# The proj middle and the first proj group change PSUM banks in a recurrent-plus-FFN layer

### Which function is being tuned?

```python
xn = layernorm(x)                                # x: (16, 4096, 1024), float32
# recurrent branch
k, v, r = (mix(xn, shift(xn)) @ W.T for W in (Wk, Wv, Wr))
s = (sigmoid(r) * wkv(k, v)) @ Wo.T              # wkv: a scan along time
# FFN branch, weights quantized to 8 bits, LoRA of rank 16 on both layers
hid = gelu(xn @ q(W_fc).T + b_fc + 2 * (xn @ A_fc.T) @ B_fc.T)           # 1024 -> 4096
ffn = hid @ q(W_proj).T + b_proj + 2 * (hid @ A_proj.T) @ B_proj.T       # 4096 -> 1024
y = x + s * silu(ffn)
```

### What does the change do?

Within each chunk the proj middle takes the bank that the first proj group had, and the first proj group takes the bank that the proj middle had. The waits of `open_a` follow: the first proj group (42) now waits for use 37 to be emptied instead of 38, the proj middle (41) for use 38 instead of 37, and the fourth proj group (45), whose bank the first one now holds, for use 42 instead of 41. The order in which ScalarE empties the uses, and the order of TensorE's work, are the same.

```diff
         def bank_a(n):
+
+            n = n + {41: 1, 42: -1}.get(n % A_LEN, 0)
             return PA[:, (n % 4) * 512:(n % 4 + 1) * 512]
...
                 def open_a(n):
                     if n >= 4:
-                        e.wait_ge(a_A, n - 3)
+
+                        e.wait_ge(a_A, n - 3 + {41: 1, 42: -1, 45: 1}.get(n % A_LEN, 0))
                     return bank_a(n)
```

### What did one profiled run look like?

The page is one execution under the profiler, slowest core; times in us unless marked ns, Lnnn a source line. Parts: engine busy times, 40 slices in busy tenths (PEclk is TensorE's granted clock), DMA queues, the critical chain, the costliest instruction groups (busy, mean ns, idle before and its releaser), DMA issues.

```text
span 3077.9 us, 42600 instructions; the slowest of 8 cores (3064.4 to 3077.9 us)
## 1 busy us (share of the span) xinstructions
PE 2818.0 (92%) x13606; PEld 1244.8 (40%) x13606; DVE 1967.1 (64%) x2791; ACT 1399.9 (45%) x1830; POOL 53.9 (2%) x81
## 2 busy tenths in 40 slices
PE   0017899999999999999999999999999999999999
PEld 0003344444444444444444444444444444444444
DVE  5567648667584856758484866758485775748382
ACT  0444417264462716355371726446271635537171
POOL 0013100000000000000000000000000000000000
PEclk9999999999999999999999999999999999999999
DMA  8848835353444625353453535344452535344341
GB/s 256 257 127 154 174 98 152 96 162 93 141 132 116 166 81 161 93 154 100 134 147 101 152 92 161 92 142 129 117 164 84 161 93 155 96 138 130 103 124 45
DMA packets 267933, 405.40 MB, mean 132 GB/s; under 512 B 97858, under 2 KB 97987, under 8 KB 267332
## 3 DMA queue, kind: packets, MB, share of 16 engines
q1 hardware_dynamic: 261700, 387.20, 44.0%
q0 software_dynamic: 6016, 15.48, 3.7%
HBM read 360.33 MB, written 48.23 MB: 133 GB/s over the span
## 4 chain that ended last, share of the span: by engine, by line
PE 67%; DVE 13%; issue 6%; DMA 5%; SPq 4%; ACT 3%; POOL 1%; DVEq 1%; ACTq 0%; POOLq 0%
PE PA L316 27%; PE PA L297 16%; PE PV L352 7%; PE PA L256 7%; PE PK L256 4%; PE PV L256 3%; DVE ext L509 2%; DMA ring<-wfc_s 2%; DVE ext L536 2%; SPq L861 1%; SPq L855 1%; SPq L881 1%; DVE den L531 1%; DMA stg<-w_wfc 1%; DVE xr L533 1%
## 5 line engine op out<-in xcount | busy, mean ns | idle before, releaser
L297 PE MATMUL PA<-xn_ct,ring 128*128 128x512 bf16 x4096 | 914.1, 381 | 30.9 <-DMA ring<-wfc_s 29.9
L316 PE MATMUL PA<-wpj,h 128*128 128x512 bf16 x4096 | 905.1, 379 | 8.5 <-ACT h L741 8.5
L297 PEld LDWEIGHTS PA<-xn_ct,ring 128*128 128x128 bf16 x4096 | 400.9, 98 | 524.7 <-issue 50.5
L316 PEld LDWEIGHTS PA<-wpj,h 128*128 128x128 bf16 x4096 | 398.4, 98 | 498.1 <-issue 21.8
L699 ACT ACTIVATE gt<-PA,scl 128x512 f32<-128x512 f32 x128 | 86.3, 687 | 785.4 <-PE PA L325 751.5
L741 ACT ACTIVATE h<-PA,vec,scl 128x512 bf16<-128x512 f32 x512 | 356.7, 777 | 1.6
L509 DVE TENSOR_TENSOR_SCAN ext<-vw,ext,PK 128x512 f32<-128x512 f32 x128 | 164.0, 1281 | 299.9 <-PE PK L256 279.5
L741 ACT ACT_TABLE_LOAD x128 | 164.2, 1283 | 283.9 <-PE PA L303 283.1
L564 DVE TENSOR_TENSOR gt<-gt,PV 128x512 f32<-128x512 f32 x128 | 87.8, 686 | 274.4 <-PE PV L352 211.8
L256 PE MATMUL PA<-xr,ring 128*128 128x512 bf16 x1024 | 226.5, 382 | 23.4 <-DVE xr L468 23.4
L256 PE MATMUL PK<-xk,ring 128*128 128x512 bf16 x1024 | 243.3, 380 | 0.6 <-DMA ring<-w_wk 0.6
(11 more groups left out here) (97 smaller groups left out, 2343.3 us busy)
## 6 DMA issues: line engine op xcount, KB each, us to landing
ring<-wfc_s SPq DMA_DIRECT2D x512, 256.0 KB, 2.8
xld<-xd SPq DMA_DIRECT2D x64, 512.0 KB, 5.7
xres<-xd SPq DMA_DIRECT2D x128, 256.0 KB, 3.2
y<-xres SPq DMA_DIRECT2D x128, 256.0 KB, 3.3
ring<-wr_s SPq DMA_DIRECT2D x120, 256.0 KB, 7.4
ring<-wk_s SPq DMA_DIRECT2D x120, 256.0 KB, 2.7
ring<-wv_s SPq DMA_DIRECT2D x120, 256.0 KB, 2.7
stg<-w_wfc SPq DMA_DIRECT2D x8, 2048.0 KB, 27.7
```

Of the source, the lines that this page charges most:

```text
L297: t = e.matmul(p, w[:, cb * 128:(cb + 1) * 128], xn_ct[:, o:o + 512], start=(cb == 0), stop=False)
L316: e.matmul(p, h[:, fb * 512 + tb * 128:fb * 512 + (tb + 1) * 128], wpj[:, o:o + 512], start=(fb == 0), stop=False)
```

### How long did it take before?

| | before |
|---|---|
| median of three runs | 3076.72 us |
| the profiled execution's own time | 3079.46 us |
| span of its slowest core (6) | 3077.9 us |
| spans of the 8 cores | 3064.4 to 3077.9 us |
| TensorE matmul busy | 2818.0 us, 92% |
| VectorE busy | 1967.1 us, 64% |
| ScalarE busy | 1399.9 us, 45% |
| granted TensorE clock, by core | 0.992 to 0.996 |
| chain that ended last, by engine | TensorE 67%, VectorE 13%, issue 6%, DMA 5%, ScalarE 3% |

### What happened to the run time?

New time over old: 0.9974, so close to no change.

Over 20 runs of each the change takes 3071.26 us against 3078.23 us for the kernel before (medians). The ratio, which leaves disturbed runs out, is 0.9974, with a 95% interval of 0.9967 to 0.9982: about 8.0 us gained.

A forecast was written before the change was run, and what follows sets the result against it. The prediction took TensorE, busy for 92% of the span, to bound the kernel; 7.5 us of recorded waits plus up to 2.2 us hidden by records gave 7.5 to 9.7 us, so 3068.0 us, range 3063.5 to 3073.0 us.

The forecast's parts named there:

- The recorded wait: At the first proj group's opening: one Gelu pass less, waits of 8.5 us in 14 chunks capped at 0.70 us each, 7.5 us gained.
- The part that the records hide: At the same opening: the last value matmul's record overlaps the next start, 14 times 0.16 us, 2.2 us more at best.
- That the gain lasts: At the next chunk's wkv part: it starts when TensorE delivers the key product, so VectorE moves forward too; no separate size.
- The rival of the prediction: At the first output group: too little slack after VectorE's last wkv product moves the 0.6 us there; 3076.7 us, within 0.2% 0.19.

### Why was the prediction right?

**The main cause.** The first proj group of each chunk needs a free bank, and with the change it takes the one that ScalarE empties first of the last four instead of the second. That removes one Gelu pass from TensorE's wait: the recorded waits at this place fell from 8.5 us in 14 chunks to 0.9 us in 3, and the stretch from the first proj group of chunk 1 to that of chunk 15 went from 2457.35 to 2448.99 us. With the new banks kept and only the wait put back to the second pass, the kernel took 0.9992 of the time before (0.9982 to 1.0002) and that stretch 2458.23 us; the change itself, run on the same chip, took 0.9971 (0.9959 to 0.9983). So it is the wait, not the banks. With the wait put at the third and the fourth pass the stretch took 2467.21 and 2478.22 us.

**The time.** Forecast were 3068.0 us against 3076.72 us, 8.7 us less. Measured were 3071.26 us over 20 runs, inside the stated range of 3063.5 to 3073.0 us; the ratio of 0.9974 makes it 8.0 us less.

**The recorded wait.** The step was: one Gelu pass is worth 0.70 us (four take 2.79 us), waits up to that size go entirely, longer ones keep the rest, together 7.5 us of 8.5. The traces show 8.5 - 0.9 = 7.6 us, and what is left sits in the three chunks that had waited longest before (0.89 to 1.19 us). The Gelu pass as the unit was shown in the other direction too: waiting for the third and the fourth pass cost 0.66 and 0.68 us more in chunk 4.

**The part that the records hide.** The step was: up to 2.2 us more, since the record of a matmul (0.38 us) reaches over the start of the next (0.22 us later), so a wait counted from the record's end is too short. Counted from the start of the last value product to the start of the first proj matmul, the 16 openings add up to 38.38 us before and 29.41 us after on the slowest cores. That is 8.97 us less, so about 1.4 us came from there, not 2.2; this term was sized too large, though called a best case. A wait that is gone gives back its hidden part, and eleven of the 14 are gone; one that is only cut keeps it (in the longest one left, 0.58 us by the starts is 0.42 us by the records). The Trainium skill's page "Perfetto Trace Analysis", section "Tensor Engine Instruction (MATMUL, LD_WEIGHTS)", says that the end of such a record is a model and not an observation; the rows here agree, with a record of 1.89 us for a product whose successor starts after 1.73 us.

**That the gain lasts.** The step was: VectorE begins the next chunk's scan when TensorE delivers the key product, so it moves forward with TensorE. VectorE's waits from 500 us on (total us, times, longest us) show it. Before:

```profile
DVE ext L509 <- PE PK L256: 259.8, 13, 23.0
```

After:

```profile
DVE ext L512 <- PE PK L259: 259.8, 13, 23.0
```

VectorE waits for the key product as long as before, to a tenth of a microsecond: it has not become the limit. The rival of the prediction, that the first output group would wait for VectorE's last wkv product instead, needed the slack between the two, 1.54 us in the chunk at 1420 us, to be used up; it shrank to 1.02 us there and was not. The other chunks show the same, with less to spare: over chunks 1 to 14 the slack was 1.15 to 1.53 us before and is 0.50 to 1.03 us after on the slowest cores, less by what the opening gained. It is smallest in chunk 13 (after, core 3):

```profile
2658.11 0.69 DVE L556 TENSOR_TENSOR sr<-num,sr 128x512 bf16<-128x512 f32 x1 [0.17 <-DVE num L552]
...
2659.30 3.62 PE L355 MATMUL PV<-wo,sr 128*128 128x512 bf16 x16
```

VectorE is done at 2658.80 and TensorE begins 0.50 us later. From 500 us on TensorE has no wait for this product on any core, before or after. So the rival did not come about, but a further gain of one Gelu pass (0.70 us) at the opening would, as an estimate from these rows, meet it in that chunk.

The fourth proj group, which now waits for the first gate pass, shows no wait: that pass ended some 10 us before the group began.

**Less than the sum.** From chunk 1 to chunk 15 the gain is 8.4 us of the 9.0 us that the openings gained; the 0.5 us that chunk 1 itself gained lies ahead of that stretch and cannot be told from the start-up. On core 3, the slowest after the change, TensorE stands still there once, 1.30 us at 431 us, until VectorE frees a bank of the output products; the kernel before has such a wait on other cores (0.65 us on core 1), so it is not shown to come from the change. The rest was not given back. The Trainium skill's "Perfetto Trace Analysis", section "Optimization Strategy", reads the same gap repeated on the engine that should be saturated as a possible lack of SBUF or PSUM for the next tile. This trace agrees, with a gap in 14 of 16 chunks that was a bank not yet free; here the order in which banks are handed on was enough, and no memory was added.

### What carries over to other kernels?

Where results rotate through a few banks and one engine computes two of them in another order than they are numbered, let the one computed first take the bank that is emptied first; it costs no instruction and no memory. Price it by one pass of the emptying engine per occurrence, capped by the wait that the bottleneck engine has there, and count that wait from start to start, since the records of pipelined matmuls hide part of it. Then see whether the engine that feeds the next stage still waits for the bottleneck as long as before: if so, the gain stays.

### What did the runs show of the hardware that was not expected?

**A longer wait can cost clock, but does not each time.** With the banks of the change and the first proj group's wait put at the fourth Gelu pass, TensorE stood still for 2.46 us in chunk 8 on core 7, and the proj group behind it took 8.75 us instead of 7.07 us. The timeline, and then the busy time and granted clock (the column after POOL) of that group's stretch and the next:

```profile
1780.48 8.75 PE L319 MATMUL PA<-wpj,h 128*128 128x512 bf16 x32 [2.46 <-ACT h L744]
```

```profile
1780.48:1789.16 8.68, 8.68 (x32) 3.42 (x32) 7.67 (x13) 4.37 (x6) 0.00 (x0) 0.80 0.30 89
1789.16:1800.00 10.84, 10.84 (x75) 4.89 (x75) 4.48 (x7) 3.60 (x5) 0.00 (x0) 1.00 0.13 26
```

The granted clock was 0.80 on the mean of the stretch, between its two levels of 1.2 and 2.4 GHz, and 1.00 after it. This happened on every core, one to three times: 17 of the 128 first proj groups of that execution (16 chunks on 8 cores) took 8.62 to 8.75 us, in chunks 5, 8, 10 and 14, behind waits of 2.04 to 2.46 us. The shortest of these waits is on core 2 in chunk 14:

```profile
2835.90 8.75 PE L319 MATMUL PA<-wpj,h 128*128 128x512 bf16 x32 [2.04 <-ACT h L744]
```

The other 111 took 7.07 us, some of them behind waits as long (2.54 us on core 3 in chunk 8), so the length of the wait alone does not decide. In the kernel before, with waits of up to 1.19 us, and in the variant that waits for the third pass, with up to 1.88 us, all 128 took 7.07 us. So the time that the variant with the fourth pass loses is not the wait alone: 1.7 to 5.0 us of it, by core, is clock. From chunk 1 to chunk 15 the cores with one slow group take 2477.4 to 2478.2 us, those with three 2480.8 to 2481.5 us. The Trainium skill's page "TensorE: Matmul & The Clock Gate", section "A second HAM failure mode: psum-queue depth-cycling", tells of a kernel whose cycling through PSUM banks idles TensorE often enough between groups of matmuls that its clock swings; the variant with the longest waits agrees in these 17 groups, with a granted clock of 0.80 over each of the two shown, and the kernel before does not.

**The start-up spreads as widely as the effect.** In the six profiled executions (the kernel before, the change twice, and the three variants that wait for the second, third and fourth pass), the first proj group of chunk 0 began between 360.46 and 368.17 us on the slowest core, 7.7 us apart, with the same instructions up to there; the longer waits account for at most 0.5 us of that. A difference of 8 us is therefore read from the stretch between two chunks or from many runs, not from two spans.
